# Quantisation of the last token tile four key tiles later, and a reordered tail, in a two-layer transformer kernel

## The chip, the core and the metric

The kernel runs on one core of one Trainium2 chip. The metric is device time in microseconds (us) of one execution, the median of several runs. The core has TensorE (PE, matrix products; PEld is its loading of the stationary operand), VectorE (DVE), ScalarE (ACT), GpSimd (POOL) and SyncE (SP, which issues the transfers). The engines run side by side, each in the order of its own program, and wait on semaphores for one another.

## The reference

The input `x` is 2 x 256 tokens of 512 numbers, the context 2 x 512 tokens of 512. Four sublayers follow one another, each on the layer norm of `x` and added to `x`. The second one's scaled weights and the sizes of heads are left out here.

```python
x = x + _L0_xattn_ref(_layernorm(x), ctx, ...)   # fake_quant(x1) @ fake_quant(ctx)
x = x + _L0_ffn_ref(_layernorm(x), ...)          # (silu(x W1) * (x W3)) W2, hidden 1376, 4-bit weights
x = x + _L1_xattn_ref(_layernorm(x), ctx, ...)   # q, k, v, rms norm of q and k, softmax(q k) v, out projection
x = x + _L1_ffn_ref(_layernorm(x), ...)          # one of 8 experts for each token

def fake_quant(x, scale, zp):
    q = jnp.clip(jnp.round(x / s + z), QMIN, QMAX)
    return (q - z) * s

# _L1_ffn_ref
selected = jnp.argmax(softmax(xf @ gate_w.T + gate_b), axis=-1)
for j in range(8):
    yj = xf @ expert_w[j].T + expert_b[j]
    out = out + jnp.where((selected == j)[:, None], yj, 0.0)
```

## The kernel before

The 512 tokens are four tiles (T = 4) of 128 rows. Each single-precision operand of a product is cut into a high and a low half-precision part, and `three()` (line 1299) takes three products for each pair. The program of each engine is written out by hand, with one semaphore for each kind of step; nothing reorders it.

**Keys.** The 8 key tiles of each half of the heads run as `k_step(half, i)`, numbered n = 8 half + i: TensorE projects tile n (12 matmuls) and turns the normalised tile n - 4 (`norm_turn`, line 1318, 4 transposes); ScalarE squares, takes the root and cuts the high part (lines 527, 531, 536); VectorE inverts (831), scales (839) and cuts the low part of tile n - 4 (847). In the second half VectorE also cuts one piece of the value weights for each tile (`v_cut_piece`, 876). `norm_turn(n)` on TensorE needs the low part of tile n - 2, because two banks of PSUM take the turned tiles in turn. Between these steps VectorE quantises the tokens for the first sublayer: `quantise_tokens(t)` (lines 879 to 884) clips in place, rounds and sums a row, after GpSimd has normalised and scaled the tile (434, 436). Tiles 0, 1 and 2 stand ahead of key tiles 5, 6 and 7, and tile 3 behind key tile 7. GpSimd goes on with the context (442 and 443, twice), which `quantise_context` takes up at i = 6 and 7.

**Tail.** The last `o_step` (1559) ends the attention. `residual(3, ...)` (1072) on VectorE adds the result to `x` (1078), takes the statistics (811, 812) and normalises (816, 817); ScalarE gives the deviation (`layer_norm_std`, 512), TensorE turns the tile (`turn_x`, 1309), ScalarE and VectorE cut it (518 and 824), TensorE computes the gate's logits. VectorE then chooses the experts (1211 to 1223) and builds a permutation (1229 to 1233). TensorE sorts the tokens by expert with it: 16 products of the high parts `xn_hi` and 16 of the low parts `xn_lo` (1627), which ScalarE (766) and GpSimd (495) have cut. GpSimd also sets `ys` to zero (492), into which the steps add. There are 11 steps (`STEPS`) of 12 matmuls, each with one tile of sorted tokens and one expert; TensorE and VectorE read the expert's number into a register (`values_load`, lines 1642 and 1282). VectorE adds up (1287), ScalarE and VectorE cut the sums (791, 1276), TensorE turns them back into the first order (1661) in the banks of the four token tiles, VectorE adds each bank to `x` (1294), SyncE stores the tile (417).

Of the kernel before, what the change touches and what calls it, by code (L numbers as in the profile page):

```python
# [71 lines left out]
def kernel_program(nc, x_in, stream, nat_in, ffn_int, ffn_scale, mask_in, small_in, shift_in, ident_in, bias_in, sort_in, out):  # L72
    with ExitStack() as ctx:
# [237 lines left out]

        def chunks(a):
            return a.rearrange("p (c n) -> p c n", c=C)
# [108 lines left out]
        def _(pool):  # L422
# [68 lines left out]
            pool.wait_ge(o_out, T)  # L491
            nc.gpsimd.memset(ys, 0.0).then_inc(ys_zero, 1)  # L492
            for t in range(T):
                pool.wait_ge(xn_hi_cut, t + 1)
                nc.gpsimd.tensor_tensor(xn_lo[:, t, :], xn[:, t, :], xn_hi[:, t, :], ALU.subtract).then_inc(
                    xn_lo_cut, 1)


        @block.scalar
        def _(act):  # L500
# [269 lines left out]
            for t in range(T):  # L770
                if t == 2:
                    layer_norm_std(3, 2, 3)
                    layer_norm_std(3, 3, 4)
                turned_x(3, [t])
                if t < 2:
                    xn_hi_part(t)
            xn_hi_part(2)
# [17 lines left out]
        def _(dve):  # L795
# [143 lines left out]
            quantise_tokens(3)  # L939
            for i in range(8):  # L940
                k_step(1, i)
                v_cut_piece(i)
                if i >= 6:
                    quantise_context(i - 6)
# [127 lines left out]
            def residual(stage, done, banks, scale):  # L1072

                lag = 1 if stage == 2 else 2
                for t in range(T + lag):
                    if t < T:
# [8 lines left out]
                    if t >= lag:  # L1085
                        turned_x(stage, [t - lag])
# [194 lines left out]
            for n in range(STEPS):  # L1281
                e = nc.values_load(step_e_int[0:1, n:n + 1], engines=(mybir.EngineType.DVE,),
                                   min_val=max(0, n - T + 1), max_val=min(EXPERTS - 1, n))
# [14 lines left out]
        def _(pe):  # L1298
# [342 lines left out]
            for n in range(STEPS):  # L1641
                e = nc.values_load(step_e_int[0:1, n:n + 1], engines=(mybir.EngineType.PE,),
                                   min_val=max(0, n - T + 1), max_val=min(EXPERTS - 1, n))
# [12 lines left out]
            for i in range(T):  # L1656
                pe.wait_ge(ys_lo_cut, i + 1)
                for t in range(T):
                    for part in (ys_hi, ys_lo):
                        last = i == T - 1 and part is ys_lo  # L1660
                        mm = nc.tensor.matmul(bank[4 + t][:], permT[:, t, i * P:(i + 1) * P], part[:, i, :],  # L1661
                                              start=False, stop=last, skip_group_check=True)
                    if last:
                        mm.then_inc(moe_out, 1)
# [90 lines left out]
```

## Time and profile before

| what | us |
|---|---|
| median of 3 runs (lowest to highest) | 649.45 (648.36 to 650.42) |
| the profiled execution, device time | 650.19 |
| its span in the trace | 648.4 |
| TensorE busy | 605.9 |
| VectorE busy | 459.9 |
| ScalarE busy | 410.4 |
| GpSimd busy | 260.5 |

The times of the trace count from the start of the span. An engine's busy time is the sum over its instructions and doesn't say what is late; for that one reads what ended each engine's idle time (the bracket at the end of a line of the timeline), the list of waits, and the chain of work that ended last, which is followed back from the last instruction. The granted clock is 1.00 where TensorE has its upper level of 2.4 GHz and 0.50 at 1.2 GHz; a stretch with both has a value between.

### The profile page before, as it was taken

What the parts mean: (1) busy time and instruction counts of PE and PEld (TensorE: products, weight loads), DVE (VectorE), ACT (ScalarE), POOL (GpSimd) and SP (SyncE); (2) the same over time, 40 slices, a digit from 0 to 9 for tenths busy, and PEclk for the clock granted to TensorE, in tenths of its full rate; (3) what the DMA queues carried; (4) which work ended last, traced back from release to release, by engine and by line L of the source; (5) the groups of instructions that cost most, each with busy time, mean ns of one, the idle gap of its engine ahead of it and who ended that gap; (6) DMA issues with size and microseconds to landing.
All of it is one profiled execution on the core that took longest, in us unless ns stands there. A gap on an engine that the chain in (4) does not pass through costs nothing.

```text
span 648.4 us, 11441 instructions
## 1 busy us (share of the span) xinstructions
PE 605.9 (93%) x3021; PEld 288.2 (44%) x3022; DVE 459.9 (71%) x1083; ACT 410.4 (63%) x1115; POOL 260.5 (40%) x203
## 2 busy tenths in 40 slices
PE   9979999999998999997899999999998999995997
PEld 7435444444443444442444444444443444443443
DVE  5897885666676778787788888888886554567333
ACT  4867345555563678788999999999995452531200
POOL 0480014244510355656877777777773000004000
PEclk9999999999998999999999999999999999995999
DMA  7911102444420298976999989899899656310001
GB/s 262 421 70 65 66 1 88 156 162 162 162 83 16 49 215 176 226 178 125 191 181 182 170 168 170 171 169 172 161 176 241 214 193 254 151 50 1 1 2 65
DMA packets 179603, 93.43 MB, mean 144 GB/s; under 512 B 170344, under 2 KB 170472, under 8 KB 175728
## 3 DMA queue, kind: packets, MB, share of 16 engines
q1 hardware_dynamic: 178992, 91.97, 56.2%
q10 hardware_dynamic: 576, 1.05, 0.4%
q8 instruction: 15, 0.25, 0.2%
q14 instruction: 20, 0.16, 0.1%
HBM read 50.00 MB, written 1.05 MB: 79 GB/s over the span
## 4 chain that ended last, share of the span: by engine, by line
PE 33%; POOL 26%; issue 24%; DVE 11%; ACT 3%; DMA 2%; POOLq 1%; ACTq 0%; DVEq 0%; SPq 0%
PE bank L1304 29%; POOL arena L483 20%; POOL arena L473 5%; PE bank L1627 1%; DMA arena<-in_stream 1%; ACT bank L527 1%; PE bank L1661 1%; DVE arena L847 1%; DVE arena L839 1%; DVE arena L958 1%; DVE arena L882 1%; DVE arena L817 1%; DVE ln_st L811 1%; POOLq L482 1%; PE bank L1322 1%
## 5 line engine op out<-in xcount | busy, mean ns | idle before, releaser
L1304 PE MATMUL bank<-arena 128*128 128x512 f16 (+1 forms) x2448 | 547.5, 380 | 23.1 <-DVE arena L1129 12.9
L1304 PEld LDWEIGHTS bank<-arena 128*128 128x128 f16 (+1 forms) x2448 | 236.2, 98 | 312.4 <-issue 36.1
L483 POOL TENSOR_TENSOR arena<-arena 128x512 f16<-128x512 f32 x128 | 148.4, 1159 | 46.3 <-ACT arena L724 45.3
L729 ACT ACTIVATE arena<-arena,lift 128x512 f32<-128x512 f32 x128 | 92.1, 719 | 13.9 <-DVE lift L1151 9.9
L807 DVE SCALAR_TENSOR_TENSOR arena<-arena 128x512 f16<-128x512 f32 (+1 forms) x104 | 71.9, 744 | 35.3 <-ACT arena L507 35.3
L1148 DVE CUSTOM_DVE_ANT_0 arena<-bank,arena 128x512 f32<-128x512 f32 x128 | 87.6, 685 | 4.8 <-POOL arena L483 4.5
L507 ACT ACTIVATE arena<-arena 128x512 f16<-128x512 f32 (+1 forms) x104 | 57.9, 618 | 40.8 <-PE bank L1304 33.1
L724 ACT ACTIVATE arena<-arena 128x512 f16<-128x512 f32 x128 | 78.8, 616 | 0.0
L473 POOL TENSOR_TENSOR arena<-arena 128x512 f16<-128x512 f32 x32 | 44.7, 1397 | 68.7 <-DVE arena L1070 68.7
L527 ACT ACTIVATE bank<-bank 128x128 f32<-128x128 f32 x192 | 50.6, 264 | 28.2 <-PE bank L1304 23.1
L453 POOL TENSOR_TENSOR arena<-arena 128x1024 f32<-128x1024 f32 x11 | 26.0, 2360 | 48.7 <-ACT arena L607 48.7
L1129 DVE SCALAR_TENSOR_TENSOR arena<-bank,arena 128x512 f16<-128x512 f32 x32 | 22.1, 692 | 28.5 <-ACT arena L713 28.5
L492 POOL MEMSET arena<- 128x2048 f32 x1 | 1.8, 1805 | 90.1 <-PE bank L1304 90.1
L527 ACT ACTIVATION_READ_ACCUMULATOR bank<-bank 128x1 f32 x192 | 36.0, 187 | 0.0
L839 DVE SCALAR_TENSOR_TENSOR arena<-bank,inv_rms 128x512 f32<-128x512 f32 x48 | 33.2, 692 | 2.7
L448 POOL TENSOR_TENSOR arena<-arena 128x512 f32<-128x512 f32 x11 | 14.0, 1273 | 50.7 <-ACT arena L612 50.7
L729 ACT ACTIVATION_READ_ACCUMULATOR arena<-arena,lift 128x1 f32 x128 | 24.1, 188 | 0.0
L1287 DVE SCALAR_TENSOR_TENSOR arena<-bank,arena 128x512 f32 (+1 forms) x11 | 8.3, 751 | 21.0 <-PE bank L1304 21.0
L1124 DVE TENSOR_TENSOR bank<-bank,inv_row 128x512 f32<-128x512 f32 x32 | 22.4, 699 | 1.1 <-PE bank L1304 0.9
L713 ACT ACTIVATE arena<-bank 128x512 f32 (+1 forms) x32 | 18.5, 578 | 7.2 <-DVE bank L1124 7.2
L1151 DVE TENSOR_REDUCE lift<-nmax 128x1 f32<-128x2 f32 x128 | 19.9, 155 | 4.4
L831 DVE RECIPROCAL inv_rms<-rms 128x4 f32<-128x4 f32 x48 | 8.4, 175 | 20.1 <-ACT rms L531 19.8
(150 smaller groups left out, 506.9 us busy)
## 6 DMA issues: line engine op xcount, KB each, us to landing
arena<-in_stream SPq DMA_DIRECT2D x28, 1024.0 KB, 4.9
arena<-in_ffn_scale SPq DMA_DIRECT2D x11, 768.0 KB, 4.7
arena<-in_ffn_int SPq DMA_DIRECT2D x11, 512.0 KB, 3.4
arena<-arena SPq DMA_TRANSPOSE x160, 3.3
arena<-in_nat SPq DMA_DIRECT2D x2, 1024.0 KB, 9.4
arena<-in_stream SPq DMA_DIRECT2D x4, 256.0 KB, 5.8
arena<-in_stream ACTq DMA_DIRECT2D x4, 256.0 KB, 6.0
arena<-in_x SPq DMA_DIRECT2D x1, 1024.0 KB, 8.8
```

Of the source, the lines that this page charges most:

```text
L453: nc.gpsimd.tensor_tensor(w13_f[par], w13_f[par], raw_sc[par][:, 0:1024], ALU.mult).then_inc(w13_scaled, 1)
L473: nc.gpsimd.tensor_tensor(q_nat[t][:, D:2 * D], xn[:, t % 2, :], q_nat[t][:, 0:D], ALU.subtract).then_inc(q_cut_lo, 1)
L483: nc.gpsimd.tensor_tensor(p_nat[u][:, S2:2 * S2], xn[:, (u + 2) % 4, :], p_nat[u][:, 0:S2], ALU.subtract).then_inc(p_lo, 1)
L507: nc.scalar.activation(target[:, p, :], chunks(ring[:, par, :])[:, p, :], ACT.Copy, scale=scale).then_inc(cut_hi, 1)
L527: nc.scalar.activation(square[:, h * HD:(h + 1) * HD], source[:, h * HD:(h + 1) * HD], ACT.Square, scale=1.0 / W_SCALE, accum_out=sumsq[:, ...
L724: nc.scalar.activation(p_nat[u][:, 0:S2], xn[:, (u + 2) % 4, :], ACT.Copy).then_inc(p_hi, 1)
L729: nc.scalar.activation(xn[:, (u + 2) % 4, :], xn[:, (u + 2) % 4, :], ACT.Exp, bias=lift[:, u % 4:u % 4 + 1], scale=-1.0, accum_out=psum_p[ ...
L807: nc.vector.scalar_tensor_tensor(lo[:, p, :], chunks(ring[:, par, :])[:, p, :], scale, hi[:, p, :], ALU.mult, ALU.subtract).then_inc(cut_l ...
L839: nc.vector.scalar_tensor_tensor(unit[:, slot, :].rearrange("p (h n) -> p h n", h=REP), source[:].rearrange("p (h n) -> p h n", h=REP), 1. ...
L1124: nc.vector.tensor_tensor(bank[6 + pair][:], bank[6 + pair][:], inv_row[:], ALU.mult).then_inc(o_scaled, 1)
L1148: nc.vector.tensor_tensor_reduce(xn[:, (u + 2) % 4, :], bank[u % 4][:], mask[:, u % 2, :], -1.0, BIG, ALU.add, ALU.min, nmax[:, u % 4, 0:1 ...
L1304: mm = nc.tensor.matmul(out_ap, w, m, start=start and n == 0, stop=stop and n == 3 * len(pairs) - 1, skip_group_check=True)
```

## The change

- `quantise_tokens(3)` on VectorE moves from ahead of the second half's key tiles to behind the fourth of them (i = 3).
- ScalarE takes the third tile's deviation ahead of the second tile's turned copy, cuts `xn_hi` of the third tile right behind its turned copy, and takes the fourth deviation after that.
- In the last residual VectorE cuts the second tile's turned low part ahead of the fourth tile's sum, not behind its statistics.
- GpSimd cuts the low parts first; the third waits until all four tiles are normalised, the fourth until the experts are chosen. The zeros are set behind them and after the permutation is complete.
- In the first and last of the 11 steps, where only one expert is possible, its number is a constant and isn't read.
- TensorE takes the last two sorted tiles together, token tile by token tile; the number of matmuls stays the same.

```diff
--- before.py
+++ after.py
@@ -309,6 +309,12 @@
             if not (isinstance(count, int) and count <= 0):
                 eng.wait_ge(s, count)
 
+        def step_expert(n, engine):
+            low, high = max(0, n - T + 1), min(EXPERTS - 1, n)
+            if low == high:
+                return low
+            return nc.values_load(step_e_int[0:1, n:n + 1], engines=(engine,), min_val=low, max_val=high)
+
         def chunks(a):
             return a.rearrange("p (c n) -> p c n", c=C)
 
@@ -488,12 +494,17 @@
                     p_lo_part(8 * g + u, u)
 
 
-            pool.wait_ge(o_out, T)
-            nc.gpsimd.memset(ys, 0.0).then_inc(ys_zero, 1)
             for t in range(T):
                 pool.wait_ge(xn_hi_cut, t + 1)
+                if t == 2:
+                    pool.wait_ge(xn_ready, 3 * T)
+                if t == 3:
+                    pool.wait_ge(chosen, 1)
                 nc.gpsimd.tensor_tensor(xn_lo[:, t, :], xn[:, t, :], xn_hi[:, t, :], ALU.subtract).then_inc(
                     xn_lo_cut, 1)
+            pool.wait_ge(o_out, T)
+            pool.wait_ge(perm_ready, T)
+            nc.gpsimd.memset(ys, 0.0).then_inc(ys_zero, 1)
 
 
         @block.scalar
@@ -768,13 +779,11 @@
             layer_norm_std(3, 0, 1)
             layer_norm_std(3, 1, 2)
             for t in range(T):
-                if t == 2:
-                    layer_norm_std(3, 2, 3)
-                    layer_norm_std(3, 3, 4)
+                if t in (1, 3):
+                    layer_norm_std(3, (t + 3) // 2, (t + 5) // 2)
                 turned_x(3, [t])
-                if t < 2:
+                if t < 3:
                     xn_hi_part(t)
-            xn_hi_part(2)
             xn_hi_part(3)
 
 
@@ -936,10 +945,11 @@
                 if i >= 5:
                     quantise_tokens(i - 5)
                 k_step(0, i)
-            quantise_tokens(3)
             for i in range(8):
                 k_step(1, i)
                 v_cut_piece(i)
+                if i == 3:
+                    quantise_tokens(3)
                 if i >= 6:
                     quantise_context(i - 6)
             k_tail(1, 4, 0)
@@ -1073,6 +1083,9 @@
 
                 lag = 1 if stage == 2 else 2
                 for t in range(T + lag):
+                    early = stage == 3 and t == T - 1
+                    if early:
+                        turned_x(stage, [t - lag])
                     if t < T:
                         dve.wait_ge(done, t + 1)
                         then(nc.vector.scalar_tensor_tensor(x_res[:, t, :], banks[t][:], scale, x_res[:, t, :],
@@ -1082,7 +1095,7 @@
 
                         for n in range(2):
                             q_norm(0, n)
-                    if t >= lag:
+                    if t >= lag and not early:
                         turned_x(stage, [t - lag])
                     if t < T:
                         layer_norm_out(stage, t)
@@ -1279,8 +1292,7 @@
             dve.wait_ge(ys_zero, 1)
             dve.wait_ge(steps_ready, 1)
             for n in range(STEPS):
-                e = nc.values_load(step_e_int[0:1, n:n + 1], engines=(mybir.EngineType.DVE,),
-                                   min_val=max(0, n - T + 1), max_val=min(EXPERTS - 1, n))
+                e = step_expert(n, mybir.EngineType.DVE)
                 rows = ys[:, bass.ds((n - e) * D, D)]
                 dve.wait_ge(e_unit, n + 1)
                 wait(dve, e_added, n)
@@ -1639,8 +1651,7 @@
             pe.wait_ge(cut_lo, C * ITEMS)
             pe.wait_ge(xs_lo_ready, C)
             for n in range(STEPS):
-                e = nc.values_load(step_e_int[0:1, n:n + 1], engines=(mybir.EngineType.PE,),
-                                   min_val=max(0, n - T + 1), max_val=min(EXPERTS - 1, n))
+                e = step_expert(n, mybir.EngineType.PE)
                 wait(pe, e_added, n - 3)
                 three(bank[n % 4][:], [((xs_hi[:, c, bass.ds((n - e) * P, P)], xs_lo[:, c, bass.ds((n - e) * P, P)]),
                                         (we_hi[:, bass.ds(e * ITEM + c * 512, 512)],
@@ -1653,15 +1664,21 @@
                 for hl in range(2):
                     nc.tensor.matmul(bank[4 + t][:], oneT[:, t, :], bias_hl[hl], start=(hl == 0), stop=False,
                                      skip_group_check=True)
-            for i in range(T):
+            def back(t, i):
+                for part in (ys_hi, ys_lo):
+                    last = i == T - 1 and part is ys_lo
+                    mm = nc.tensor.matmul(bank[4 + t][:], permT[:, t, i * P:(i + 1) * P], part[:, i, :],
+                                          start=False, stop=last, skip_group_check=True)
+                return mm
+
+            for i in range(T - 2):
                 pe.wait_ge(ys_lo_cut, i + 1)
                 for t in range(T):
-                    for part in (ys_hi, ys_lo):
-                        last = i == T - 1 and part is ys_lo
-                        mm = nc.tensor.matmul(bank[4 + t][:], permT[:, t, i * P:(i + 1) * P], part[:, i, :],
-                                              start=False, stop=last, skip_group_check=True)
-                    if last:
-                        mm.then_inc(moe_out, 1)
+                    back(t, i)
+            pe.wait_ge(ys_lo_cut, T)
+            for t in range(T):
+                back(t, T - 2)
+                back(t, T - 1).then_inc(moe_out, 1)
 
 
 def hidden_tiles(a):
```

## Rows read from the trace of the kernel before

**Rows 1.** the timeline, 36 to 52 us: start, us, engine, line, operation, idle before, releaser.

```profile
36.94 0.42 DVE L881 TENSOR_SCALAR arena<-arena 128x512 f32<-128x512 f32 x1
...
38.23 0.69 DVE L884 TENSOR_REDUCE row_sum<-arena 128x1 f32<-128x512 bf16 x1
...
40.20 1.90 POOL L443 TENSOR_SCALAR arena<-arena 128x2048 f32<-128x2048 f32 x1
...
40.31 2.07 DVE L881 TENSOR_SCALAR arena<-arena 128x512 f32<-128x512 f32 x1
...
42.41 2.17 DVE L882 TENSOR_SCALAR arena<-arena 128x512 bf16<-128x512 f32 x1
...
44.39 1.94 POOL L443 TENSOR_SCALAR arena<-arena 128x2048 f32<-128x2048 f32 x1
...
44.62 0.69 DVE L884 TENSOR_REDUCE row_sum<-arena 128x1 f32<-128x512 bf16 x1
...
46.91 1.02 PE L1322 MATMUL bank<-ident,arena 128*128 128x128 f32 x4 [3.22 <-DVE arena L847]
...
47.73 4.09 PE L1304 MATMUL bank<-arena 128*128 128x512 f16 x12
```

**Rows 2.** busy time by stretch: engines' busy us (instructions), granted clock, DMA share, GB/s.

```profile
46.90:52.00 5.10, 5.08 (x20) 2.71 (x21) 4.54 (x9) 1.48 (x4) 0.00 (x0) 0.67 0.00 0
```

**Rows 3.** the chain that ended last, start and us: one undisturbed key tile on TensorE.

```profile
52.25 2.59 PE bank L1304 x12
54.84 0.44 PE bank L1322 x4
```

**Rows 4.** the timeline, VectorE in the second half of the key tiles.

```profile
54.91 0.68 DVE L876 SCALAR_TENSOR_TENSOR arena<-arena 128x512 f16<-128x512 f32 x1
...
56.46 0.18 DVE L831 RECIPROCAL inv_rms<-rms 128x4 f32<-128x4 f32 x1 [0.86 <-ACT rms L531]
```

**Rows 5.** the timeline of the tail, 581 to 593 us, all engines.

```profile
581.81 0.66 DVE L824 TENSOR_TENSOR arena<-bank,arena 128x512 f16<-128x512 f32 x1
...
582.09 1.46 PE L1304 MATMUL bank<-arena 128*128 128x512 f16 x6
...
583.31 0.28 ACT L512 ACTIVATE ln_sd<-ln_mv,eps 128x1 f32<-128x1 f32 x1
...
583.62 1.80 POOL L492 MEMSET arena<- 128x2048 f32 x1 [90.14 <-PE bank L1304]
...
583.83 1.87 DVE L817 TENSOR_SCALAR arena<-arena,ln_mv,ln_r 128x512 f32<-128x512 f32 x1
...
585.62 0.67 DVE L1078 SCALAR_TENSOR_TENSOR arena<-bank,arena 128x512 f32<-128x512 f32 x1
...
588.52 1.12 PE L1314 MATMUL bank<-ident,arena 128*128 128x128 f32 x4 [1.81 <-DVE arena L817]
...
590.86 2.27 POOL L495 TENSOR_TENSOR arena<-arena 128x512 f16<-128x512 f32 x2 [3.03 <-ACT arena L766]
...
592.02 1.16 DVE L1215 TENSOR_TENSOR arena<-arena,top 128x32 f32<-128x32 f32 x1
```

**Rows 6.** the chain that ended last, at the start of the experts' steps.

```profile
606.09 0.86 issue
```

**Rows 7.** instructions of line 1642 after 600 us: ns min/median/max, first and last start.

```profile
L1642 PEldq TENSOR_LOAD <-arena x11: 296/303/488, 606.1 to 630.2; - x11
```

**Rows 8.** the timeline of the end, from 636 us.

```profile
636.32 1.47 DVE L1276 TENSOR_TENSOR arena<-arena 128x512 f16<-128x512 f32 x2
...
637.37 7.08 PE L1661 MATMUL bank<-arena 128*128 128x512 f16 x32
...
643.20 2.48 DVE L1294 TENSOR_TENSOR arena<-bank,arena 128x512 f32<-128x512 f32 x4 [5.41 <-PE bank L1661]
```

**Rows 9.** busy time by stretch: TensorE in the sort, columns as above.

```profile
596.30:600.00 3.70, 3.62 (x9) 1.27 (x10) 3.39 (x15) 0.61 (x2) 0.00 (x0) 0.51 0.00 0
```

**Rows 10.** who waited for whom, 24 to 98 us: total, times, longest us.

```profile
ACT bank L527 <- DMA arena<-in_stream: 3.3, 1, 3.3
```

## The prediction

> **What bounds the kernel now.** I read the page first: TensorE is busy for 605.9 of 648.4 us, so whatever moves the time must either take idle time from TensorE, with the slow clock that follows it, or shorten the tail, where TensorE waits for the other engines. I then followed the chain of waits through the two places that the change touches, and looked up in the timeline what stood ahead of each late step on its engine.
>
> In the key tiles the longest wait of TensorE is the 3.22 us ahead of the transposes at 46.91, released by a low part on VectorE [rows 1]. VectorE was late because the fourth tile's quantisation stood in front. For the third tile the same three operations run from 36.94 to 38.92, 1.98 us. For the fourth they run from 40.31 to 45.31, 5.00 us: the clipping takes 2.07 where it took 0.42, and the rounding takes 2.17. GpSimd is at its context beside them, and the clipping ends only after GpSimd's instruction that began at 40.20 (42.10). So two fast copies from SBUF to SBUF on VectorE were held until GpSimd's instruction was over; the reduction behind them (0.69 both times) was not [rows 1]. After the wait TensorE's granted clock has a mean of 0.67 over 46.9 to 52.0 [rows 2], and the product at 47.73 takes 4.09 us [rows 1], where an undisturbed one takes 2.59, and 0.44 for the transposes [rows 3].
>
> In the tail the chain of waits goes through nearly every engine. The other places are read there, each under its part.
>
> **Part 1: the quantisation four key tiles later.** What it removes: 5.00 us of VectorE work ahead of the scaling and the low part that TensorE waits for. They come that much earlier, at about 42, and TensorE is then not late: its product ends at 46.91 - 3.22 = 43.69. From there to the end of the next product (47.73 + 4.09 = 51.82) it took 8.13 us [rows 1]; an undisturbed tile takes 2.59 + 0.44 = 3.03 [rows 3]. The gain is 8.13 - 3.03 = 5.1 us, about 3.2 of it wait and 1.9 slow clock.
>
> What it adds: the same three instructions behind the piece at i = 3, which begins at 54.91 before [rows 4], so the quantisation begins at about 54.91 + 0.68 - 5.1 = 50.5. GpSimd's last context instruction ends at 44.39 + 1.94 = 46.33 [rows 1], and nothing of the change moves it. So I price them at the free 1.98 us and not at 5.00. What is queued behind them is the scaling of the next tile. VectorE idles 0.86 us for each tile there [rows 4], so it is 1.98 - 0.86 = 1.1 us late for one tile, 0.3 for the next, and on time for the third. TensorE's transposes want the low part two tiles (6 us) later and its products the scaled tile four tiles later: the cost is 0. If that cover were gone, it would be 1.1. No transfer is issued by the moved step. The piece at i = 3, which releases the next weight transfer on SyncE, stands ahead of it and moves forward with the rest.
>
> Everything behind the key tiles follows from them in order, so I carry the 5.1 us to the end.
>
> **Part 2: deviations and the last sum.** Before, ScalarE gives the third deviation at 583.31 only, behind the second tile's copies; VectorE then normalises the third tile beside GpSimd's memset (583.62 to 585.42) and is held to the end of that: 1.87 us. The fourth sum therefore begins at 585.62, although its product ended at 582.09 + 1.46 = 583.55 [rows 5]. After, the third deviation comes before VectorE has ended the first tile's low part (582.47), and the memset is gone from there. A normalisation (about 0.7 with its reciprocal; held by GpSimd's first low part, if that comes first, at most 1.1 more) and the second tile's low part (0.66) fill the time to 583.8, just behind the product. From the fourth sum to the turning of the fourth tile it took 588.52 - 585.62 = 2.90 us [rows 5]; the second tile's low part has gone from that stretch, but most of it lay beside ScalarE's deviation, so I take 2.75. The fourth tile turns at 586.6 and not at 588.5: 1.9 us. Bounds: 0.8 if the lock is paid in full, 2.6 if the transposes (1.12 us, at the slow clock) take the 0.44 of [rows 3].
>
> **Part 3: the low parts and the zeros.** The comparison at 592.02 takes 1.16 us beside GpSimd's low parts, which end at 590.86 + 2.27 = 593.13, 0.05 ahead of it [rows 5]; a small VectorE operation takes 0.18 [rows 4]. After, the third low part (1.14) begins when the fourth tile is normalised and is over before the logits are there, and the fourth waits for the choice. I take 0.97 gained; the bounds are 0 and 1.0. The fourth low part then lies beside the counting on TensorE; the sort wants it only after its first 16 products. The memset comes behind the permutation, beside small VectorE operations, which it can hold for at most 1.8 us [rows 5]. They feed the steps 9 us later, so 0; without that cover, 1.8.
>
> **Part 4: one step's register.** TensorE is idle for 0.86 us ahead of the first step [rows 6], and 11 register loads begin at 606.1, in that gap [rows 7]. The chain calls the gap "issue": TensorE waited for nothing else there that the profile shows. So nearly all of it goes: 0.85, between 0 and 0.86. The last step's load is hidden behind the products before it: 0.
>
> **Part 5: the last sorted tiles.** The low parts end at 636.32 + 1.47 = 637.79; TensorE begins at 637.37 and runs 32 matmuls without a pause in 7.08 us, (7.08 - 0.38) / 31 = 0.216 each. VectorE's four additions begin at 643.20 and take 2.48 [rows 8]. Before, the banks are complete after 26, 28, 30 and 32 matmuls, closer together than VectorE's 0.62, so VectorE ends last, at 645.68. After, they are complete after 20, 24, 28 and 32; nothing waits, since the parts are there long before. The first addition begins at 641.9, and the last at 644.5 behind the 32nd matmul, ending at 645.1 to 645.2: 0.5 us. The bounds are 0.4 and 0.6.
>
> **The sum** is 5.1 + 1.9 + 0.97 + 0.85 + 0.5 = 9.3 us. The profiled execution took 650.19, 1.79 of it around the span of 648.4, and comes to 640.9. It lies 0.74 above the median, and from that the sum gives 649.45 - 9.3 = 640.2.
>
> **The clock in the sort.** In the tail TensorE has 0.51 of its clock until 600, 9 matmuls in 3.70 us [rows 9]; I leave that as it is, though the sort now comes at another moment. The Trainium skill (TensorE: Matmul & The Clock Gate, Part 1) says that the gate's watch runs freely and isn't restarted by a kernel, so that the moment at which the clock rises differs from run to run. One execution can't show that. By that rule the time would spread from about 638.4 to 642.0, by the working under the first rival.
>
> **The rivals.**
> 1. The clock rises at another moment of the sort. Nine matmuls at half speed cost 3.70 - 9 x 0.216 = 1.8 us [rows 8, 9]. If it has risen by the start, 1.8 is gained: 638.4; if it stays low for nine matmuls more, 1.8 is lost: 642.0. For it: shorter pauses ahead of the sort, and a start at another moment. Against: the pauses remain. Chance 0.22.
> 2. The key tiles' gain is swallowed behind them: another wait takes its place. For it: ScalarE waited 3.3 us for a weight transfer just there [rows 10], and that transfer doesn't come earlier. Against: ScalarE was through with that tile before VectorE, and TensorE is busy nearly without a break from there to the q tiles. With all 5.1 gone: 645.3. Chance 0.10, 0.03 of it that much of the tail goes too and the time is within 0.3%.
> 3. The new order in the tail doesn't do what it says: the first low part on GpSimd begins just ahead of the third normalisation, holds it for its 1.1 us, and the fourth sum is late as before. Then part 2 brings 0.8: 641.3. Chance 0.07.
> 4. Slower: the clock doesn't come back in the sort at all. All 32 products at half speed cost 23 x 0.216 = 5.0 us more than now; the steps follow at half speed, 12 x 0.216 = 2.6 us more for each. From the second such step on the gain of 9.3 is used up; with four of them the time is 640.2 + 5.0 + 10.4 = 655.6. Against: now it comes back within 3.7 us of dense products. Chance 0.03.
>
> **How the numbers follow.** The forecast has the remaining 0.58. The range, 638.3 to 643.0, takes in rivals 1 and 3 and, above, an uncovered quantisation (1.1) or a register still read (0.85) with a late clock; it leaves out rivals 2 and 4. About 0.3% is what a measurement of this kernel can tell from no change. Faster by more: 0.94, within: 0.03, slower by more: 0.03.
>
> **What would show it.** In the changed kernel's trace: clipping at about 0.42 and rounding at 0.8 us behind the fourth piece, no wait of TensorE over 1 us in the second half of the key tiles, and full clock there; the third normalisation at 0.55 to 1.7 us and the fourth sum within 0.5 us of its product; the comparison at about 0.2; no idle time ahead of the first step; the last addition starting with the last bank. I am wrong if the quantisation meets GpSimd again, or if the key phase ends 5 us earlier and the attention does not.

## The result, and the profile after

The changed kernel takes 638.02 us (median of 6 executions, 637.57 to 639.83), the kernel before beside it 648.45 (6 executions, 647.85 to 650.42). The ratio is 0.9842, with a 95% interval of 0.9824 to 0.9861. It is faster by 10.4 us between the medians, where 9.3 were forecast, and the median lies 0.3 us below the low end of the range, 638.3. A second set of five executions on another chip gave 639.30 beside 648.99, a ratio of 0.9847 (0.9826 to 0.9869).

The profiled execution of the changed kernel took 638.16 us, with a span of 636.4, against 650.19 and 648.4. The lines of its profile that answer to the rows of before follow.

The timeline of the key tiles (start, us, engine, line, operation, idle before):

```profile
40.88 2.75 PE L1316 MATMUL bank<-arena 128*128 128x512 f16 x12
...
43.47 0.60 PE L1334 MATMUL bank<-ident,arena 128*128 128x128 f32 x4
...
43.91 2.75 PE L1316 MATMUL bank<-arena 128*128 128x512 f16 x12
...
44.59 2.20 POOL L449 TENSOR_SCALAR arena<-arena 128x2048 f32<-128x2048 f32 x1
...
50.35 0.42 DVE L890 TENSOR_SCALAR arena<-arena 128x512 f32<-128x512 f32 x1
...
50.80 0.43 DVE L891 TENSOR_SCALAR arena<-arena 128x512 bf16<-128x512 f32 x1
...
51.26 0.69 DVE L893 TENSOR_REDUCE row_sum<-arena 128x1 f32<-128x512 bf16 x1
```

TensorE goes from the product at 40.88 to the turning at 43.47 and the next product at 43.91 without a wait. Before, 3.22 us of idle time stood there, and the product took 4.09 [rows 1]. The fourth quantisation now begins at 50.35, when GpSimd's last context instruction (44.59 to 46.79) is over; clipping and rounding take 0.42 and 0.43. The product ends at 46.66 where it ended at 51.82: 5.2 us.

Busy time and granted clock by stretch (us and instructions of PE, PEld, DVE, ACT and POOL, then the clock, DMA share, GB/s):

```profile
46.90:52.00 5.10, 5.10 (x28) 2.65 (x27) 4.14 (x9) 4.64 (x22) 0.00 (x0) 1.00 0.10 13
...
586.20:589.40 3.20, 3.20 (x8) 1.09 (x9) 2.97 (x12) 0.60 (x1) 1.80 (x1) 0.51 0.00 0
589.40:595.00 5.60, 5.60 (x32) 2.71 (x31) 3.19 (x10) 1.79 (x3) 0.00 (x0) 1.00 0.00 0
```

The first row answers to [rows 2]: the clock is 1.00 there now. In the tail it is still low in the sort's beginning, 0.51, as in [rows 9], and full from 589.4.

The timeline of the tail:

```profile
575.23 0.29 ACT L523 ACTIVATE ln_sd<-ln_mv,eps 128x1 f32<-128x1 f32 x1 [0.25 <-DVE ln_mv L821]
...
575.88 0.62 DVE L826 TENSOR_SCALAR arena<-arena,ln_mv,ln_r 128x512 f32<-128x512 f32 x1
...
577.02 0.68 DVE L1091 SCALAR_TENSOR_TENSOR arena<-bank,arena 128x512 f32<-128x512 f32 x1
...
579.80 0.65 PE L1326 MATMUL bank<-ident,arena 128*128 128x128 f32 x4 [2.23 <-DVE arena L826]
...
582.82 0.19 DVE L1228 TENSOR_TENSOR arena<-arena,top 128x32 f32<-128x32 f32 x1
...
587.36 1.80 POOL L507 MEMSET arena<- 128x2048 f32 x1 [2.07 <-DVE arena L1246]
587.75 0.16 DVE L1255 TENSOR_TENSOR arena<-arena 128x21 f32<-128x21 f32 x1
```

The third deviation is given at 575.23, the third normalisation takes 0.62, and the fourth sum begins at 577.02, 0.16 after its product ended (575.40 + 1.46). Before, it was 2.07 late [rows 5]. The transposes at 579.80 take 0.65 where they took 1.12, and the comparison at 582.82 takes 0.19 where it took 1.16. The memset at 587.36 holds nothing: the operation of VectorE that starts beside it at 587.75 takes 0.16.

The chain that ended last, at the start of the steps (start, us):

```profile
594.80 0.89 PE bank L1645 x16
595.70 28.63 PE bank L1316 x132
```

The 0.86 us of "issue" [rows 6] is down to 0.01.

The timeline of the end:

```profile
626.09 7.08 PE L1670 MATMUL bank<-arena 128*128 128x512 f16 x32
630.61 0.69 DVE L1306 TENSOR_TENSOR arena<-bank,arena 128x512 f32<-128x512 f32 x1 [4.11 <-PE bank L1670]
...
633.21 0.69 DVE L1306 TENSOR_TENSOR arena<-bank,arena 128x512 f32<-128x512 f32 x1 [0.17 <-PE bank L1670]
```

VectorE's additions now wait for their banks one by one, and the last begins 0.04 after TensorE's last matmul (633.17). From the first matmul to the end of the last addition it takes 633.90 - 626.09 = 7.81 us; before, 645.68 - 637.37 = 8.31 [rows 8].

The two profiled spans differ by 12.0 us, and this is where they lie, each number a difference of two times in the two timelines:

| stretch | before | after | gain | forecast |
|---|---|---|---|---|
| to the end of the product that was late | 51.82 | 46.66 | 5.16 | 5.1 |
| from there to the first sum of the last residual | 523.13 | 521.59 | 1.54 | 0 |
| to the turning of the fourth tile | 13.57 | 11.55 | 2.02 | 1.9 |
| to the logits on VectorE (transposes at full clock) | 3.05 | 2.57 | 0.48 | 0, a bound |
| to the sort | 4.81 | 3.83 | 0.98 | 0.97 |
| to the first step | 10.58 | 9.48 | 1.10 | 0.85 |
| to the end of the last addition | 38.72 | 38.22 | 0.50 | 0.5 |
| to the end of the span | 2.72 | 2.50 | 0.22 | 0 |

### The profile page after: what moved, and what is told of

The parts are those of the page before. It is cut to its first block, busy times and chain, and to the rows that moved or that the text cites. A ratio compares the mean times of both kernels' runs of the same rounds, so it can differ in the third digit from the quotient of the medians.

```text
span 636.4 us, 11432 instructions
## 1 busy us (share of the span) xinstructions
PE 601.3 (94%) x3021; PEld 286.0 (45%) x3022; DVE 454.5 (71%) x1083; ACT 409.5 (64%) x1115; POOL 260.8 (41%) x203
## 4 chain that ended last, share of the span: by engine, by line
POOL 27%; issue 26%; PE 25%; DVE 13%; ACT 4%; DMA 3%; POOLq 1%; ACTq 0%; SPq 0%; DVEq 0%
PE bank L1316 21%; POOL arena L489 21%; POOL arena L479 5%; DMA arena<-in_stream 2%; PE bank L1639 1%; PE bank L1670 1%; DVE ln_st L820 1%; ACT bank L538 1%; DVE arena L816 1%; DVE arena L1010 1%; DMA arena<-in_ffn_scale 1%; DVE arena L968 1%; DVE arena L848 1%; DVE arena L1002 1%; DVE arena L856 1%
## 5 line engine op out<-in xcount | busy, mean ns | idle before, releaser
L489 POOL TENSOR_TENSOR arena<-arena 128x512 f16<-128x512 f32 x128 | 148.2, 1158 | 46.3 <-ACT arena L735 45.4
L479 POOL TENSOR_TENSOR arena<-arena 128x512 f16<-128x512 f32 x32 | 44.7, 1395 | 68.6 <-DVE arena L1080 68.6
L503 POOL TENSOR_TENSOR arena<-arena 128x512 f16<-128x512 f32 x4 | 4.6, 1158 | 93.9 <-ACT arena L777 88.9
L1132 DVE COPY inv_row<-bank 128x512 f32<-128x512 f32 x32 | 22.1, 690 | 0.0
```

The source lines that it names most:

```text
L479: nc.gpsimd.tensor_tensor(q_nat[t][:, D:2 * D], xn[:, t % 2, :], q_nat[t][:, 0:D], ALU.subtract).then_inc(q_cut_lo, 1)
L489: nc.gpsimd.tensor_tensor(p_nat[u][:, S2:2 * S2], xn[:, (u + 2) % 4, :], p_nat[u][:, 0:S2], ALU.subtract).then_inc(p_lo, 1)
```

## The experiments

All are compared with the kernel before, run on the same chip beside them (medians 648.7 to 649.5 us). Where a part is measured on the trace, the length is from the first sum of the last residual to the span's end: 73.5 us before, 68.1 in the changed kernel.

### Part 1 alone, and the tail alone

```diff
+++ quant_only (from the kernel before)
-            quantise_tokens(3)
             for i in range(8):
                 k_step(1, i)
                 v_cut_piece(i)
+                if i == 3:
+                    quantise_tokens(3)
```

> Part 1 alone: the kernel before with the fourth quantisation behind the fourth piece of the second half. If part 1 is worth what was summed, it is 5.1 us faster than before and the key tiles run without a wait of TensorE over 1 us, the moved clipping at about 0.42 us and rounding at 0.8. If a later wait swallows it (rival 2), the key phase ends 5 us earlier but the time is within 2 us of before. The slow clock at the start of the q tiles (0.50 from 207.4 to 210.8 before) may stay or go; if its place is chance, it is there in some executions and not in others, some 1.4 us apart.

It took 644.67 us beside 649.5: ratio 0.9928 (0.9904 to 0.9952), 4.7 us. So the gain of the key tiles reaches the end, and rival 2 fell in the large. But the profiled execution, the slowest of its set at 646.03, shows waits that the sum didn't have. They are these, from 24 to 98 us (total, times, longest), then the timeline, then the stretch at the q tiles (columns as above):

```profile
ACT bank L527 <- DMA arena<-in_stream: 5.9, 1, 5.9
...
PE bank L1323 <- DVE arena L847: 3.1, 5, 1.3
```

```profile
43.91 1.90 POOL L443 TENSOR_SCALAR arena<-arena 128x2048 f32<-128x2048 f32 x1
43.94 2.41 DVE L876 SCALAR_TENSOR_TENSOR arena<-arena 128x512 f16<-128x512 f32 x1
...
44.16 0.63 PE L1323 MATMUL bank<-ident,arena 128*128 128x128 f32 x4 [0.79 <-DVE arena L847]
...
47.96 0.63 PE L1323 MATMUL bank<-ident,arena 128*128 128x128 f32 x4 [0.58 <-DVE arena L847]
```

```profile
202.00:207.00 5.00, 3.63 (x13) 1.85 (x14) 3.33 (x8) 1.09 (x3) 0.00 (x0) 0.66 0.00 0
```

ScalarE waited 5.9 us for the weight transfer and not 3.3 [rows 10]. TensorE's waits of this kind are 3.1 us in five pieces; three of them, 1.7 us, are in the changed kernel's trace as well. The other two are the ones shown. The 0.79 us come behind the late transfer: with the quantisation gone from VectorE's queue the transfer is what comes last, if it lands late. The 0.58 us come from GpSimd again: the cuts of the value weights now lie beside its context instructions, and the one at 43.94 took 2.41 us where it takes 0.68 [rows 4]. In the changed kernel's trace two such cuts took 0.87 each, and TensorE waited for neither. The low clock at the start of the q tiles is there too, 0.66 over these 5 us, though the key tiles ran at full clock.

```diff
+++ tail_only (from the changed kernel)
+            quantise_tokens(3)
             for i in range(8):
                 k_step(1, i)
                 v_cut_piece(i)
-                if i == 3:
-                    quantise_tokens(3)
```

> Parts 2 to 5 alone: the changed kernel with the quantisation where it was. By the sum 4.2 us faster than before; by the changed kernel's trace, where the tail from the first sum of the last residual to the end is 5.3 us shorter, between 4.2 and 5.3. If the tail's gain hangs on the earlier start of the tail (another moment of the clock), it is under 4.2.

644.91 us beside 649.5: ratio 0.9937 (0.9913 to 0.9961), 4.1 us. On the trace the tail is 68.1 us, the same as in the changed kernel, without any earlier start. That is 5.3 less than in the profile of before, and 4.8 less than in the traces of quant_only and of pool_after_quant (the next run), which have the tail of before and 72.9 us. By the times the two parts bring 4.7 and 4.1 of about 10, each known to 1.6 us only, so that the times alone don't show the parts to be independent; for the tail its equal length does.

### Is it the lock, or the order?

The lock is short for this: an instruction of VectorE isn't over before the instruction of GpSimd that runs beside it [rows 1].

```diff
+++ pool_after_quant (from the kernel before)
+            pool.wait_ge(q1_ready, T)
             for b in range(B):
                 pool.wait_ge(nat_loaded[b], 16)
```

> The kernel before, with nothing moved on VectorE; only GpSimd's scaling of the context waits until the four tiles are quantised. If the held clipping and rounding come from GpSimd's instructions beside them, the fourth quantisation takes 2.0 us and not 5.0, TensorE waits under 0.8 us for the low part, the clock stays at 1.00, and about 4.5 us of part 1's 5.1 are gained. If the quantisation is slow there for another reason (its operands, the reduction), it stays at 5 us and the time at that of before.

643.97 us beside 649.5: ratio 0.9922 (0.9898 to 0.9945), 5.1 us, as much as part 1 brings. The timeline:

```profile
40.18 0.42 DVE L882 TENSOR_SCALAR arena<-arena 128x512 f32<-128x512 f32 x1
...
40.63 0.43 DVE L883 TENSOR_SCALAR arena<-arena 128x512 bf16<-128x512 f32 x1
...
41.09 0.69 DVE L885 TENSOR_REDUCE row_sum<-arena 128x1 f32<-128x512 bf16 x1
...
41.88 2.06 POOL L443 TENSOR_SCALAR arena<-arena,cst,small 128x2048 f32<-128x2048 f32 x1 [4.08 <-DVE row_sum L885]
...
43.16 1.30 DVE L877 SCALAR_TENSOR_TENSOR arena<-arena 128x512 f16<-128x512 f32 x1
...
43.86 2.75 PE L1305 MATMUL bank<-arena 128*128 128x512 f16 x12
```

The clipping and the rounding take 0.42 and 0.43 in their old place, ahead of the key tile, and TensorE's product comes at 43.86 (43.91 in the changed kernel). So the three instructions of 2 us cost nothing there. Of the 5.00 us of [rows 1], the 3 us of lock brought about the whole loss, the wait and the slow clock behind it.

```diff
+++ quant_first_tile (from the changed kernel)
-                if i == 3:
+                if i == 0:
                     quantise_tokens(3)
```

> The changed kernel with the fourth quantisation behind the first tile of the second half (i = 0), where GpSimd is still at its context, and not behind the fourth. If what part 1 gained is the lock's absence, clipping and rounding take about 2 us each again, VectorE is some 5 us late, TensorE waits 2 to 3 us ahead of a turning, the clock falls, and 3 to 4.5 us of the 5.1 are lost. If it is enough that the scaling of the next tile comes first, the loss is under 1 us.

641.14 us (four executions, 639.12 to 645.85) beside 648.7: ratio 0.9888 (0.9833 to 0.9943), some 2.7 us more than changed_again by the ratios, but the intervals overlap. On the profile:

```profile
37.83 2.21 POOL L448 TENSOR_SCALAR arena<-arena,cst,small 128x2048 f32<-128x2048 f32 x1
...
42.00 2.74 POOL L448 TENSOR_SCALAR arena<-arena,cst,small 128x2048 f32<-128x2048 f32 x1
...
42.49 0.41 DVE L890 TENSOR_SCALAR arena<-arena 128x512 f32<-128x512 f32 x1
...
42.94 2.09 DVE L891 TENSOR_SCALAR arena<-arena 128x512 bf16<-128x512 f32 x1
...
45.06 0.69 DVE L893 TENSOR_REDUCE row_sum<-arena 128x1 f32<-128x512 bf16 x1
...
47.36 0.63 PE L1334 MATMUL bank<-ident,arena 128*128 128x128 f32 x4 [0.72 <-DVE arena L856]
```

By these rows the clipping (42.49 to 42.90) lay inside GpSimd's instruction of 42.00 and wasn't held; that instruction took 2.74 us, where the same line takes 2.21 at 37.83. Which of the two waited for the other the rows don't show. Only the rounding was held (2.09), so the quantisation took 3.26 us and not 5. TensorE waited 0.72 us ahead of the turning and 1.1 us were lost by the end of the key phase; its clock didn't fall there. The expected 3 to 4.5 us was too much. What the lock costs depends on which instruction meets which, and once the next tile's scaling has gone ahead, TensorE has slack to cover a part of it.

### The parts of the tail, one taken back at a time

The four kernels here take 640.0 to 640.3 us, 0.7 to 1.0 more than the changed kernel in its second set, and their intervals overlap with its own. The times can't tell the parts apart; what each is worth is read from its trace.

```diff
+++ old_deviations (from the changed kernel)
-                if t in (1, 3):
-                    layer_norm_std(3, (t + 3) // 2, (t + 5) // 2)
+                if t == 2:
+                    layer_norm_std(3, 2, 3)
+                    layer_norm_std(3, 3, 4)
                 turned_x(3, [t])
-                if t < 3:
+                if t < 2:
                     xn_hi_part(t)
+            xn_hi_part(2)
             xn_hi_part(3)
...
-                    early = stage == 3 and t == T - 1
+                    early = False
```

> The changed kernel with the old order of deviations and of the last sum on ScalarE and VectorE; GpSimd as changed. By part 2 the fourth tile is turned 1.9 us later after its product, less what the memset held before (GpSimd's second low part now stands there: up to 1.1 us of lock). So 0.7 to 2.0 us longer, and the transposes at the slow clock again (0.5 more). If only the memset was at fault, the normalisation of the third tile takes under 1 us and the cost is under 0.7.

639.99 us beside 648.99: ratio 0.9865 (0.9842 to 0.9888). Its timeline:

```profile
576.49 0.28 ACT L523 ACTIVATE ln_sd<-ln_mv,eps 128x1 f32<-128x1 f32 x1
576.67 1.15 POOL L503 TENSOR_TENSOR arena<-arena 128x512 f16<-128x512 f32 x1 [0.57 <-ACT arena L777]
...
577.00 1.10 DVE L828 TENSOR_SCALAR arena<-arena,ln_mv,ln_r 128x512 f32<-128x512 f32 x1
...
580.93 1.11 PE L1328 MATMUL bank<-ident,arena 128*128 128x128 f32 x4 [1.83 <-DVE arena L828]
...
584.42 0.19 DVE L1230 TENSOR_TENSOR arena<-arena,top 128x32 f32<-128x32 f32 x1
```

The third deviation is late again, the normalisation is held by GpSimd's low part (1.10 where it takes 0.55 alone), and the transposes are at the slow clock. From the first sum to the turning it took 12.80 us against 11.55 in the changed kernel, and to the logits 15.85 against 14.12: 1.7 us with the clock. To the span's end it is 69.2 against 68.1, 1.0 only, since the sort took 7.90 us and not 8.60. So the order is worth 1.3 of part 2's 2.0 with GpSimd's new order in place; the other 0.7 I put down to the memset, which no run here separates from the old order. The comparison, at 584.42, takes 0.19 here too: with GpSimd's waits in place it is free without the new order of deviations.

```diff
+++ old_zeros (from the changed kernel)
+            pool.wait_ge(o_out, T)
+            nc.gpsimd.memset(ys, 0.0).then_inc(ys_zero, 1)
             for t in range(T):
                 pool.wait_ge(xn_hi_cut, t + 1)
-                if t == 2:
-                    pool.wait_ge(xn_ready, 3 * T)
-                if t == 3:
-                    pool.wait_ge(chosen, 1)
                 nc.gpsimd.tensor_tensor(xn_lo[:, t, :], xn[:, t, :], xn_hi[:, t, :], ALU.subtract).then_inc(
                     xn_lo_cut, 1)
-            pool.wait_ge(o_out, T)
-            pool.wait_ge(perm_ready, T)
-            nc.gpsimd.memset(ys, 0.0).then_inc(ys_zero, 1)
```

> The changed kernel with GpSimd's old order in the tail (zeros first, then the four low parts without further waits). By part 3 the comparison is held again: up to 1.0 us. The memset now begins when the fourth product ends, beside the fourth sum, and the first two low parts stand beside the fourth normalisation, which may be held for up to 1.1. So 1.0 to 2.0 us longer from the last residual's first sum to the end. If the order on ScalarE and VectorE alone did it, under 0.3.

640.03 us beside 648.7: ratio 0.986 (0.9834 to 0.9886). On the trace:

```profile
577.24 1.80 POOL L498 MEMSET arena<- 128x2048 f32 x1 [90.14 <-PE bank L1311]
...
579.00 4.68 POOL L501 TENSOR_TENSOR arena<-arena 128x512 f16<-128x512 f32 x4
...
579.44 0.99 DVE L821 TENSOR_SCALAR arena<-arena,ln_mv,ln_r 128x512 f32<-128x512 f32 x1
...
583.52 0.20 DVE L1223 TENSOR_TENSOR arena<-arena,top 128x32 f32<-128x32 f32 x1
```

The fourth normalisation is held for 0.44 (0.99), but the comparison at 583.52 is not: the four low parts run as one block and end at 583.68, just as it begins, and it takes 0.20. The logits come 0.4 us later after the first sum than in the changed kernel, and the length to the span's end is 68.1, the same, since the sort was 0.4 shorter (8.22). So the 0.97 us of part 3 come with the new order of deviations alone as well as with GpSimd's waits alone. With that in place, GpSimd's order brings at most 0.4.

```diff
+++ register_read (from the changed kernel)
             low, high = max(0, n - T + 1), min(EXPERTS - 1, n)
-            if low == high:
-                return low
             return nc.values_load(step_e_int[0:1, n:n + 1], engines=(engine,), min_val=low, max_val=high)
```

> The changed kernel with the first and last step's expert read into the register again. By part 4, 0.85 us of idle time is back ahead of the first step and the time from the last residual's first sum to the end is 0.85 longer. If the load is hidden by the transposes ahead of it, nothing changes.

640.27 us beside 648.99: ratio 0.9871 (0.985 to 0.9892). The chain, and the fourth tile's transposes in the timeline:

```profile
595.13 0.89 PE bank L1643 x16
596.02 0.83 issue
```

```profile
579.66 1.11 PE L1324 MATMUL bank<-ident,arena 128*128 128x128 f32 x4 [2.23 <-DVE arena L824]
```

The idle time is back, 0.83 us, as worked out. The length from the first sum to the span's end is 69.4 us, 1.25 more than in the changed kernel and not 0.85: the other 0.4 is the clock, which was low at the transposes, although nothing ahead of them differs from the changed kernel.

```diff
+++ old_return (from the changed kernel)
-            for i in range(T - 2):
+            for i in range(T):
                 pe.wait_ge(ys_lo_cut, i + 1)
                 for t in range(T):
-                    back(t, i)
-            pe.wait_ge(ys_lo_cut, T)
-            for t in range(T):
-                back(t, T - 2)
-                back(t, T - 1).then_inc(moe_out, 1)
+                    for part in (ys_hi, ys_lo):
...
+                    if last:
+                        mm.then_inc(moe_out, 1)
```

> The changed kernel with the last two sorted tiles one after the other again. By part 5 VectorE's last addition ends 0.5 us later after TensorE's first matmul of that stretch (8.3 against 7.8 us). If the stores at the end are what counts, the span's end moves by another 0.2; if the additions are hidden, by nothing.

639.97 us beside 648.7: ratio 0.986 (0.9824 to 0.9895).

```profile
627.67 7.08 PE L1672 MATMUL bank<-arena 128*128 128x512 f16 x32
633.49 2.48 DVE L1306 TENSOR_TENSOR arena<-bank,arena 128x512 f32<-128x512 f32 x4 [5.40 <-PE bank L1672]
```

From the first matmul to the end of the last addition 8.30 us against 7.81, and from there to the span's end 2.73 against 2.50: 0.49 and 0.23. The stores go out further apart when the additions do, and the last one ends sooner.

### The clock

```diff
+++ filled_pauses (from the changed kernel; warm_up(n, b): n products 128x128 into bank b)
+            warm_up(12, 3)
             turn_x(2, [0])
+            warm_up(22, 3)
             q_group(0, 0)
...
                        for c in range(C)]).then_inc(logits, 1)
+                if t in (0, 2, 3):
+                    warm_up([32, 0, 10, 26][t], 1)
```

> The changed kernel with small products (128x128, results unused) in the pauses of TensorE: 12 and 22 at the start of the q tiles, 32, 10 and 26 in the tail. If the slow clock follows the pauses, the granted clock stays at 1.00 in both places, the sort takes 6.9 us and not 8.6, and the time is about 1.7 us below the changed kernel, with the upper set of its times (639.7 to 639.8 beside 637.6 to 638.2) gone. If the slow clock comes from somewhere else, the clock falls as before and the fillers at half speed cost 1 to 3 us.

639.67 us (five executions, 638.20 to 639.98) beside 649.5: ratio 0.9847 (0.9821 to 0.9872), no better than the changed kernel. The clock followed the pauses: in the profiled execution it stayed at 1.00 at the q tiles and in the tail, and two of the others had a mean clock of 1.00 throughout. In the remaining three the mean was 0.997. The profiled one, which is one of them, shows where it fell: at the end of the attention, where TensorE waits for the last transposes. Its timeline there and in the sort:

```profile
491.54 8.75 PE L1316 MATMUL bank<-arena 128*128 128x512 f16 x32 [2.26 <-DVE arena L1142]
...
588.39 1.67 DVE L1246 TENSOR_SCALAR arena<-arena 128x512 f16<-128x512 f32 x4
...
589.02 7.61 PE L1643 MATMUL bank<-arena 128*128 128x512 f16 x32 [0.74 <-DVE arena L1246]
```

It waited 2.26 us there (0.87 in the changed kernel), the clock was low from 492.2 to 495.6, and the end of the attention was 3 us later. The tail was 67.1 us, 1.0 shorter than in the changed kernel. The sort took 7.61 us at full clock and not the 6.9 expected: VectorE makes the four pieces of the permutation from 588.39 to 590.06, 0.42 each, and the sort's first products follow them. So the low clock costs the sort 8.82 - 7.61 = 1.2 us in the kernel before.

```diff
+++ fill_all (from filled_pauses)
                 if g == G - 1:
                     spread_sums(g, pair)
+                    if pair == 0:
+                        pe.wait_ge(masked, 8 * G)
+                    warm_up([9, 12][pair], 0)
```

> As filled_pauses, and 9 and 12 small products more ahead of the last two groups of attention values, where TensorE waits 0.70 and 0.87 us for the last transposes. If the clock that fell there at 492.2 in filled_pauses was what ate its gain, the granted clock is 1.00 everywhere and the time 1 to 2 us below the changed kernel beside it. If the fillers cost what they save, it is the same as the changed kernel.

638.74 us (637.85 to 639.00) beside 648.99 and beside 639.30 of the changed kernel: ratio 0.9839 (0.9821 to 0.9856) against 0.9847. The two can't be told apart. The clock of 1.00 everywhere that was expected didn't come: in the profiled execution it fell inside the sort (0.50 from 588 to 590), which took 9.20 us. The spread is smaller, 1.2 us against 2.3, but two executions with a mean clock of 1.00 took 637.85 and 639.00: not the clock alone makes the spread.

### The changed kernel again

The changed kernel, without an edit.

> The changed kernel itself once more, beside the three others on one chip. If the gain over the forecast (10.4 us between medians of six, 9.3 summed) is the clock's at the start of the q tiles and chance in the few runs of before, the executions differ by 1.4 to 2 us with the mean clock and the gain lies between 9.3 and 10.5. If a part was undersized in itself, the gain is over 10 in executions of equal clock too, and the part shows it in the runs beside this.

639.30 us (637.83 to 640.17) beside 648.99 (648.00 to 650.40). Over both chips, the seven executions with a mean clock of 0.995 took 637.6 to 639.3, the four with 0.989 to 0.992 took 639.7 to 640.2. The kernel before has the same two groups: on the first two chips of the experiments, the seven executions at 0.989 lie at 647.9 to 648.7 and the eleven at 0.981 to 0.984 at 648.8 to 650.5 (two more: 646.0 at 0.991, 649.0 at 0.986). Between the two groups of the higher clock the means differ by 10.0 us (648.1 and 638.1), between those of the lower by 9.9 (649.8 and 640.0). The groups were formed after the times were known. The profiled execution, 639.30 at a clock of 0.995, shows another source of the spread, a wait of 1.3 us inside the second sublayer, which is 0.2 in the changed kernel's other trace (total, times, longest):

```profile
PE bank L1316 <- DVE arena L1061: 1.5, 2, 1.3
```

## Why the prediction was right or wrong

**What failed** is the anchor, and with it terms that the sum put at nothing. The measured median, 638.02, is 2.2 us below the 640.2 of the forecast. 1.0 of it is the anchor (649.45 taken, 648.45 measured), 0.7 are gains that were not summed (0.48 at the transposes, 0.22 at the last stores), and the rest is within the interval of the ratio. The parts themselves were near their sizes.

**Part 1 (5.1) held**: 5.2 on the trace, 4.7 of time by itself. The reading that the lock made VectorE late held too, by pool_after_quant. What the prediction did not see is that the lock alone was the loss, so that a wait on GpSimd does as much as the move. Nor did it see that the move brings the cuts of the value weights beside GpSimd. With the weight transfer that rival 2 named, that made the key phase late in quant_only's profiled execution: the products behind it begin at 75.46 and not at 73.78. Of these 1.7 us, 0.7 were there at the first of the two waits shown and 0.8 more at the second.

**Part 2 (1.9) held** at 2.02. **The term that was mis-sized** is the transposes behind it: I took the slow clock there as it was and kept the fast one for a bound. They ran at the fast one, and the logits came 0.48 earlier. This is not so in every execution. Of the seven traces with the new order of deviations and no fillers, six have the transposes at 0.65 to 0.66 us and register_read has 1.11; the four with the old order have 0.95 to 1.12.

**Part 3 (0.97)** was right in size. Its cause, GpSimd's waits, is enough by itself (old_deviations), but so is part 2's order (old_zeros); the prediction had only the first. The memset's price of 0 held, and the bound of 1.8 was far too wide. The Trainium skill (SBUF — State Buffer, Who interferes with whom) says that a VectorE instruction with two inputs in SBUF contends with a GpSimd instruction that reads SBUF, and not with one that only writes it. The trace agrees: the operation at 587.75, with two such inputs, took 0.16 beside the memset.

**Parts 4 and 5 (0.85 and 0.5) held**: 0.83 to 0.86 and 0.5. Not summed was 0.22 of the last stores (0.23 in old_return). The 0.22 of the sort (8.60 us against 8.82) is no part's gain: two more traces with the tail of before have 8.40 and 8.42, and the seven with the new order of deviations have 8.22 to 8.69.

**The sum and its anchor.** With the 0.48 and the 0.22 that were not summed the sum is 10.0, and the groups of equal kind show 10.0 and 9.9. The larger miss is the anchor. I took the median of three executions, 649.45, as the kernel's; six gave 648.45. Where the clock falls for one stretch more, an execution is 1.4 to 2 us longer, and the profiled one of before was of that kind: its clock fell at the q tiles, where the changed kernel's profile has 1.00. That this can be chance and not the change is shown by old_return, the changed kernel up to its last 12 us: in its profile the clock is low again from 201.6 to 205.0. Of the seven traces of kernels that are the changed one up to there, two have it (quant_only and old_return). Both traces with the quantisation in its old place and GpSimd as before have it, so it may also have become rarer; two traces can't show that. The 1.4 of the 12.0 us between the two spans I count to no part. With 648.45 as the anchor the same sum gives 639.1, and with the missing terms 638.4, against 638.02; what is left is within the interval of the ratio (1.2 us each way). In the second set, 639.30 beside 648.99, the time lies inside the range. So that the first set fell 0.3 below it is partly luck, as staying inside would have been.

**Rival 1** had a mechanism that is there, at too high a price. It put the slow stretch of the sort at 3.70 - 9 x 0.216 = 1.8 us, as if TensorE alone set the pace. The first products follow VectorE's permutation, and at full clock the sort still takes 7.61 (filled_pauses): 1.2 us can be gained, and by that the low end would have been 639.0. In the two main profiles the sort differs by 0.2, the q tiles by 1.4. The Trainium skill (TensorE: Matmul & The Clock Gate, Part 1) has the clock rise at a moment that differs from run to run. The traces agree: in the seven with the new order of deviations the sort takes 8.22 to 8.69 us, and the mean clock of the changed kernel is 0.989 to 0.995. I should have widened the range on the low side by this for the anchor, not only for the tail. **Rival 3** didn't come: GpSimd's first low part (from 575.06) held the third normalisation by 0.07. **Rival 4** didn't come: the clock rose within 3.2 us of the sort.

## What to carry to other kernels

Where a VectorE instruction takes several times its usual length, look at what GpSimd runs beside it before moving anything: a wait that keeps the two apart can be worth the whole stall, and slack of a couple of us may hide the rest. Then look at what the move brings beside GpSimd in its place. Before anchoring a forecast on a few executions, look at where TensorE's clock falls in the profiled one, and count such a stretch as chance on both sides of the sum. Of several edits in one chain, undo each in the changed kernel: two of them can remove the same wait.

## What the runs showed of the hardware

The cut of the value weights on VectorE, with two inputs in SBUF, takes 0.68 us alone and took 1.30 (pool_after_quant, 43.16) and 2.41 (quant_only, 43.94) beside GpSimd's scaling: not only copies and scalings meet GpSimd. In the kernel before, the idle time ahead of the first step went with the register load; it was 0.86 us there and 0.83 in register_read. The loads of the later steps cost nothing beside running products: with them the 132 products of the changed kernel's steps take 28.63 us, 0.217 each.
